# Two long attentions: sums from paired key tiles, values by even and odd key tiles in four column tiles, stores awaited a group later

**Profiler page.** One profiled execution on the slowest core, in us unless ns is written; L12 is line 12 of the kernel. 1 busy time (PEld: TensorE's weight loads), 2 busy tenths in 40 slices (PEclk: granted clock), 3 DMA queues, 4 the chain that ended last, 5 costly groups with the idle time before them and its releaser, 6 DMA issues. The chain is left out here.

```text
span 6093.6 us, 115896 instructions
## 1 busy us (share of the span) xinstructions
PE 5255.4 (86%) x37854; PEld 3675.7 (60%) x37854; DVE 2653.1 (44%) x5586; ACT 1860.5 (31%) x3748; POOL 1349.5 (22%) x2221
## 2 busy tenths in 40 slices
PE   8699889983899999858988799999997878748995
PEld 6466445542777777645674455555555766627774
DVE  4355556652111111143653566666664545630003
ACT  3255335530111111022531344444443213401111
POOL 1444322223100000023431211111112213531001
PEclk9799989996999999978799899999998988879997
DMA  7899545542221221144642555555554226524444
GB/s 256 242 267 266 169 126 130 130 110 65 94 98 70 98 78 63 65 148 113 122 112 95 142 132 133 133 133 133 134 134 119 86 88 128 130 65 150 156 153 132
DMA packets 725440, 791.81 MB, mean 130 GB/s; under 512 B 278588, under 2 KB 543168, under 8 KB 717072
## 3 DMA queue, kind: packets, MB, share of 16 engines
q1 hardware_dynamic: 655424, 608.19, 37.8%
q0 software_dynamic: 58080, 160.35, 8.8%
q10 hardware_dynamic: 11760, 21.11, 1.0%
HBM read 586.81 MB, written 202.62 MB: 130 GB/s over the span
## 5 line engine op out<-in xcount | busy, mean ns | idle before, releaser
L1560 DVE TENSOR_REDUCE rec_nmax<-rec_S 112x1 f32<-112x1024 f32 x512 | 627.2, 1225 | 392.8 <-PE rec_S L1443 384.1
L2495 PE MATMUL exp_ring<-exp_hT,exp_w 128*128 128x280 f32 x3072 | 731.8, 400 | 12.7 <-DVE exp_hT L2556 7.9
L2480 PE MATMUL exp_ring<-exp_xT,exp_w 128*128 128x280 f32 x3072 | 732.3, 401 | 4.5 <-DVE exp_o L2572 3.4
L2495 PEld LDWEIGHTS exp_ring<-exp_hT,exp_w 128*128 128x128 f32 x3072 | 581.2, 190 | 158.2 <-DVE exp_hT L2556 9.9
L2480 PEld LDWEIGHTS exp_ring<-exp_xT,exp_w 128*128 128x128 f32 x3072 | 585.2, 191 | 147.5 <-issue 4.5
L1520 ACT ACTIVATE rec_PT<-rec_ST 128x896 f32<-128x896 f32 x512 | 469.5, 917 | 426.2 <-PE rec_ST L1466 426.2
L1479 PE MATMUL rec_O<-rec_PT,rec_V 128*32 128x224 f32 x4096 | 487.0, 359 | 0.6 <-ACT rec_W L1530 0.6
L1482 PE MATMUL rec_O<-rec_PT,rec_ones 128*32 128x224 f32 x4096 | 487.0, 359 | 0.0
L1465 PE MATMUL rec_ST<-rec_Q,rec_K 96*128 96x224 bf16 x2048 | 440.5, 262 | 0.0
L1466 PE MATMUL rec_ST<-rec_Q,rec_K 98*128 98x224 bf16 x2048 | 439.0, 261 | 0.0
L1443 PE MATMUL rec_S<-rec_K,rec_Q 96*112 96x512 bf16 x1024 | 330.4, 404 | 5.1 <-DVE rec_nmax L1560 5.1
(11 more groups left out here) (375 smaller groups left out, 9953.5 us busy)
## 6 DMA issues: line engine op xcount, KB each, us to landing
exp_w<-in_w SPq DMA_DIRECT2D x64, 1024.0 KB, 9.1
rec_K<-scr_pk_h SPq DMA_DIRECT2D x192, 256.0 KB, 4.4
exp_w<-in_fc SPq DMA_DIRECT2D x32, 1024.0 KB, 8.7
exp_w<-in_pj SPq DMA_DIRECT2D x32, 1024.0 KB, 13.5
rec_K<-scr_pk_m SPq DMA_DIRECT2D x128, 256.0 KB, 4.2
rec_rows<-scr_pv SPq DMA_DIRECT2D x64, 512.0 KB
xat_K<-scr_ck_h SPq DMA_DIRECT2D x96, 187.5 KB, 3.5
rec_K<-scr_pk_l SPq DMA_DIRECT2D x64, 256.0 KB, 5.2
```

What stands on the lines that cost most here:

```text
L1560: nc.vector.tensor_reduce(nmax[i][:, a:a + 1], S[:, :, 0:ncb], mybir.AxisListType.XY, ALU.max, negate=True).then_inc(max_done.sem, 1)
L2480: ins = nc.tensor.matmul(bank[:, :hc], w1s[:, c, f * 128:(f + 1) * 128], xT[:, c, s * hc:(s + 1) * hc], start=(c == 0), stop=(c == C - 1))
L2495: ins = nc.tensor.matmul(bank[:, :hc], w2s[:, f, c * 128:(c + 1) * 128], hT[:, f, s * hc:(s + 1) * hc], start=(f == 0), stop=(f == FC - 1))
```

**Starting point.**

| | kernel before |
|---|---|
| median of three runs | 6091.99 us |
| the profiled execution: its own time | 6095.15 us |
| its span | 6093.6 us |
| TensorE matmul busy | 5255.4 us (86%) |
| VectorE busy | 2653.1 us (44%) |
| ScalarE busy | 1860.5 us (31%) |
| GpSimd busy | 1349.5 us (22%) |
| `rec`, four groups of TensorE: `S`, `ST` (two lines), values of `O`, sums of `O` | 330.4, 440.5 + 439.0, 487.0, 487.0 us |

**Computes.**

```python
# xat: 750 keys
scores = jnp.einsum('nqhd,nkhd->nhqk', q, k) / jnp.sqrt(jnp.float32(EMBED))
attn = jax.nn.softmax(scores, axis=-1)
out = jnp.einsum('nhqk,nkhd->nqhd', attn, v).reshape(N, L, EMBED)
...
# rec: p = 2 past states of 1024 keys
rscores = jnp.einsum('bhsd,pbhtd->pbhst', rq, rk) * SCALE
rattn = jax.nn.softmax(rscores, axis=-1)
rctx = jnp.einsum('pbhst,pbhtd->pbhsd', rattn, rv)
```

**Patch.** In both stages GpSimd now adds `PT` of the first half of the key tiles to that of the second half, into a new tile `PS` (`pair_up`, twice per pair of heads), and the product with ones runs over `PS`, so over half as many tiles. The four column tiles of `O`, which held values and sums of two heads, now hold the values of two heads for even and for odd key tiles, in columns 0 to 223, and the sums likewise in columns 224 to 447. ScalarE copies `O` in two instructions of 64 partitions by 448, and GpSimd's two sorting copies become two additions (even plus odd). TensorE's loop takes two quarters at a time: scores, turned scores, turned scores, scores, rows of the maxima, values, values. ScalarE issues its exponentials ahead of the copies of the maxima, and GpSimd waits for the store of a group of heads one group later.

```diff
--- before.py
+++ after.py
@@ -1284,7 +1284,9 @@
     nt = nk // kt
     ncb = nk // 2
     halves = [list(range(0, 4)), list(range(4, nt))]
-    quarter = [halves[0][:2], halves[0][2:], halves[1][:len(halves[1]) // 2], halves[1][len(halves[1]) // 2:]]
+
+    third = [[0, 1], list(range(2, nt - 2)), [nt - 2, nt - 1]]
+    n2 = nt // 2
     GB = 2
     NP = 2 * GB
     steps = npast * B * HG // GB
@@ -1298,9 +1300,10 @@
         V = [r.sb(f"V{u}", [kt, nt, 4, HD]) for u in range(GB)]
         ones = r.sb("ones", [kt, HD])
         PT = [[r.sb(f"PT{w}{i}", [kt, nt, T]) for i in range(2)] for w in range(2)]
+        PS = [[r.sb(f"PS{w}{i}", [kt, n2, T]) for i in range(2)] for w in range(2)]
         nmax = [r.sb(f"nmax{i}", [TP, NA]) for i in range(2)]
         shift = [r.sb(f"shift{i}", [TP, NA, 2], BF16) for i in range(2)]
-        W = [r.sb(f"W{w}", [128, T]) for w in range(2)]
+        W = [[r.sb(f"W{w}{x}", [64, 2 * T]) for x in range(2)] for w in range(2)]
         val = [r.sb(f"val{w}", [128, T]) for w in range(2)]
         tot = [r.sb(f"tot{w}", [128, T]) for w in range(2)]
         inv = r.sb("inv", [128, T])
@@ -1315,11 +1318,12 @@
         v_made = Flow(r.sem("v_made"), 1, GB)
         by_pair = lambda name, k: Flow(r.sem(name), k, NP)
         s_done, max_done, st_done, exp_done = (by_pair(s, 4) for s in ("s_done", "max_done", "st_done", "exp_done"))
+        paired = by_pair("paired", 2)
         cast_done, shift_done, row_done, row_out = (by_pair(s, 2) for s in ("cast_done", "shift_done", "row_done", "row_out"))
-        av_done, o_out, sorted_out = by_pair("av_done", 1), by_pair("o_out", 1), by_pair("sorted_out", 2)
+        av_done, o_out, sorted_out = by_pair("av_done", 1), by_pair("o_out", 2), by_pair("sorted_out", 2)
         inv_done = Flow(r.sem("inv_done"), 2, GB)
         norm_done, out_free = (Flow(r.sem(s), 1, GB) for s in ("norm_done", "out_free"))
-        out_stored = [r.event(f"out_stored{w}", 16, False) for w in range(GB)]
+        out_stored = [Flow(r.sem(f"out_stored{w}"), 16, 1, False) for w in range(GB)]
         block = ctx.enter_context(nc.Block())
 
         def ok(first, last):
@@ -1375,7 +1379,7 @@
                 pool.wait_ge(ones_set, u + 1)
             pool.memset(ones[:, :], 1.0).then_inc(ones_set, 1)
             pool.wait_ge(ones_set, GB + 1)
-            for e in (sorted_out, out_free, v_made):
+            for e in (sorted_out, out_free, v_made, paired):
                 pool.sem_inc(e.sem, e.items * e.k)
 
             def make_v(it, G, pair=None):
@@ -1387,41 +1391,63 @@
                 pool.nop(nofuse=True)
                 nc.gpsimd.tensor_copy(V[u][:, :, :, :], rows[u][:, :, :].rearrange("p t (h d) -> p t h d", h=4)).then_inc(v_made.sem, 1)
 
-            def sort_out(it, n, made=None):
+            def sort_out(it, n, added):
                 w = n // 2 % GB
-                if made is not None:
-                    pool.wait_ge(v_made.sem, v_made.at(it, made))
+                if added:
+                    pool.wait_ge(paired.sem, paired.at(it, n + 1))
                 pool.wait_ge(o_out.sem, o_out.at(it, n))
                 pool.wait_ge(norm_done.sem, norm_done.at(it, n // 2 - 2))
                 pool.nop(nofuse=True)
                 rows_of_pair = slice(64 * (n % 2), 64 * (n % 2) + 64)
                 pool.wait_ge(sorted_out.sem, sorted_out.at(it, n, 0))
                 pool.nop(nofuse=True)
-                nc.gpsimd.tensor_copy(val[w][rows_of_pair, :], W[n % 2][0:64, :]).then_inc(sorted_out.sem, 1)
+                nc.gpsimd.tensor_tensor(val[w][rows_of_pair, :], W[n % 2][0][:, 0:T], W[n % 2][1][:, 0:T], ALU.add).then_inc(sorted_out.sem, 1)
                 pool.wait_ge(sorted_out.sem, sorted_out.at(it, n, 1))
                 pool.nop(nofuse=True)
-                nc.gpsimd.tensor_copy(tot[w][rows_of_pair, :], W[n % 2][64:128, :]).then_inc(sorted_out.sem, 1)
+                nc.gpsimd.tensor_tensor(tot[w][rows_of_pair, :], W[n % 2][0][:, T:2 * T], W[n % 2][1][:, T:2 * T], ALU.add).then_inc(sorted_out.sem, 1)
+
+            def pair_up(it, n, i, pair=None, made=None):
+                pool.wait_ge(exp_done.sem, exp_done.at(it, n, 2 * i + 2))
+                pool.wait_ge(av_done.sem, av_done.at(it, n - 2))
+                pool.wait_ge(paired.sem, paired.at(it, n, i))
+                if pair is not None:
+                    pool.wait_ge(sorted_out.sem, sorted_out.at(it, pair))
+                if made is not None:
+                    pool.wait_ge(v_made.sem, v_made.at(it, made))
+                pool.nop(nofuse=True)
+                nc.gpsimd.tensor_tensor(PS[n % 2][i][:, :, :], PT[n % 2][i][:, 0:n2, :], PT[n % 2][i][:, n2:nt, :], ALU.add).then_inc(paired.sem, 1)
 
             def store_out(it, G):
                 w = G % GB
                 pool.wait_ge(norm_done.sem, norm_done.at(it, G))
                 pool.nop(nofuse=True)
                 pool.dma_start(out[bass.ds((it * GB + G) * 128, 128), :], o_sb[w][:, :]).then_inc(out_stored[w].sem, 16)
-                pool.wait_ge(out_stored[w].sem, it * 16 + ((G // GB) * 16 + 16))
+
+            def free_out(it, G):
+                pool.wait_ge(out_stored[G % GB].sem, out_stored[G % GB].at(it, G // GB))
                 pool.sem_inc(out_free.sem, 1)
 
             def body(it, first, last):
                 have = ok(first, last)
                 for n in pairs(last):
+                    if have(n - 1):
+                        pair_up(it, n - 1, 1)
                     if have(n - 2):
-                        sort_out(it, n - 2, n // 2 if n % 2 == 0 and have(n) else None)
+                        sort_out(it, n - 2, have(n - 1))
                     if n % 2 == 1 and have(n + 1):
                         make_v(it, n // 2 + 1, n - 2 if have(n - 2) else None)
+                    if have(n):
+                        made = (n + 1) // 2 if n % 2 == 0 or have(n + 1) else None
+                        pair_up(it, n, 0, n - 2 if have(n - 2) else None, made)
+                    if n % 2 == 0 and have(n - 6):
+                        free_out(it, (n - 6) // 2)
                     if n % 2 == 0 and have(n - 4):
                         store_out(it, (n - 4) // 2)
 
             make_v(0, 0)
             each(pool, body)
+            for w in range(GB):
+                pool.wait_ge(out_stored[w].sem, out_stored[w].at(steps - 1, 0))
 
         @block.tensor
         def _(pe):
@@ -1472,32 +1498,40 @@
                     if n % 2 == 0:
                         pe.wait_ge(v_made.sem, v_made.at(it, n // 2))
                     pe.wait_ge(o_out.sem, o_out.at(it, n - 1))
-                pe.wait_ge(exp_done.sem, exp_done.at(it, n, 3 if j < 2 else 4))
+                if j < 3:
+                    pe.wait_ge(exp_done.sem, exp_done.at(it, n, 3 if third[j][-1] < 4 else 4))
+                    pe.nop(nofuse=True)
+                    for t in third[j]:
+                        for i in range(2):
+                            row = 32 * i + 64 * (t % 2)
+                            nc.tensor.matmul(O[row:row + 32, 0:T], V[u][:, t, 2 * (n % 2) + i, :], PT[n % 2][i][:, t, :],
+                                             start=(t < 2), stop=(t >= nt - 2), skip_group_check=True)
+                    return
+                pe.wait_ge(paired.sem, paired.at(it, n))
                 pe.nop(nofuse=True)
-                for t in quarter[j]:
+                for t in range(n2):
                     for i in range(2):
-                        nc.tensor.matmul(O[32 * i:32 * i + 32, 0:T], V[u][:, t, 2 * (n % 2) + i, :], PT[n % 2][i][:, t, :],
-                                         start=(t == 0), stop=(t == nt - 1), skip_group_check=True)
-                    for i in range(2):
-                        ins = nc.tensor.matmul(O[64 + 32 * i:96 + 32 * i, 0:T], ones[:, :], PT[n % 2][i][:, t, :],
-                                               start=(t == 0), stop=(t == nt - 1), skip_group_check=True)
-                if j == 3:
-                    ins.then_inc(av_done.sem, 1)
+                        row = 32 * i + 64 * (t % 2)
+                        ins = nc.tensor.matmul(O[row:row + 32, T:2 * T], ones[:, :], PS[n % 2][i][:, t, :],
+                                               start=(t < 2), stop=(t >= n2 - 2), skip_group_check=True)
+                ins.then_inc(av_done.sem, 1)
 
             def body(it, first, last):
                 have = ok(first, last)
                 for n in pairs(last):
-                    for j in range(4):
+                    for i in range(2):
                         if have(n + 1):
-                            scores(it, n + 1, j)
-                        if j == 1 and have(n):
-                            rows_of_max(it, n, 1)
-                        if j == 3 and have(n + 1):
-                            rows_of_max(it, n + 1, 0)
+                            scores(it, n + 1, 2 * i)
                         if have(n):
-                            scores_T(it, n, j)
```

(16 more changed lines are left out.)

**Outcome.** Change in run time: -0.47%.

| | before | after |
|---|---|---|
| median time | 6081.05 us (20 runs) | 6053.22 us (20 runs) |
| the profiled execution's span | 6093.6 us | 6064.9 us |
| values of `O`, first to last matmul, `rec` | 1217.4 us, 9.51 per pair of heads | 1187.7 us, 9.28 per pair |
| the same, `xat` | 485.9 us, 7.59 per pair | 477.5 us, 7.46 per pair |
| TensorE matmul / VectorE / GpSimd busy | 5255.4 / 2653.1 / 1349.5 us | 5005.1 / 2947.9 / 2203.1 us |

The ratio of after to before is 0.9953, with a 95% interval from 0.993 to 0.9975: a small gain, 28 us by the medians, where 162 us were forecast. The stages are told from the first to the last matmul of the values, divided by 128 and 64 pairs of heads.

What follows compares the result with a forecast made beforehand. The prediction took TensorE to bound both stages: 6092 us, less 199 (150 in `rec`, 49 in `xat`), plus 37 coming back at the score buffer `S`, gives 5930 us, with a range of 5870 to 6010.

Steps and rivals of the forecast that it cites:

- TensorE bounded both stages: In `rec` and `xat`, TensorE sets the pace: busy 1217 of 1218 us and 485 of 486 us.
- GpSimd's work fits, so nothing more ends on the path: Per pair of heads, GpSimd's two 2.08 us additions make about 6.5 us of work, within 8.6; sums are wanted later.
- two changes of tile shape less: On TensorE, two entries and exits per pair of heads instead of four, in both stages: 0.38 us less per pair.
- Fewer steps for the sums: On TensorE, 16 steps per pair become 8 and 4 in `rec` (0.79 us less); 12 become 6 and 4 in `xat`.
- the chain: At `S`, score product through maximum to next scores: 2.0 to 2.25 us, against 2.1 left by TensorE; 37 us back in all.
- ScalarE's second copy: On ScalarE, the added second copy fits too, so it adds nothing to the path.
- The rival named in the forecast: GpSimd's additions take 3.5 us and pace `rec`, about 6100 us; chances 0.05 for within 0.5%, 0.04 for slower.

**Why the prediction was wrong.**

**TensorE bounded both stages: right.** The forecast took it for the limit of both attentions, the context stage (`xat`) and the past-state stage (`rec`). It was busy for 1217 of 1218 us in the past-state stage and 485 of 486 in the context stage. Taking work from it shortened them as soon as nothing else stood in the way: with only the new order of its instructions (and ScalarE's) in the kernel before, 6072.55 us became 5901.3.

**GpSimd's work fits, so nothing more ends on the path: this is the step that failed.** GpSimd had room, and an addition took the 2.08 us that the forecast took for it. But the forecast asked only whether the sums would be ready in time and whether GpSimd would keep pace. It did not ask what VectorE does while an addition runs. VectorE's cast of two maxima, 0.17 us in the kernel before, is held until GpSimd's addition ends: one cast started at 4001.64, 0.17 us after an addition had started, and ended at 4003.58, 0.03 us after that addition's end. The maximum behind it came late, the one score buffer stayed full, and TensorE stood for 1.12 us. Over the past-state stage 256 casts took 219.1 us, 0.86 us each, and TensorE's idle time before score matmuls, put down to the maxima, was 145.9 us.

The main cause of the measured outcome is this hold, and it is worth 213 to 223 us, 213 where each kernel is compared with the runs of before beside it (ratios 0.9602 and 0.9953). With the cast and the subtraction of the changed kernel made by three small reductions, which ran at 0.15 to 0.16 us under the same additions, the time fell from 6053.22 to 5829.82 us; a pair of heads in the past-state stage took 8.06 us instead of 9.28, in the context stage 6.53 instead of 7.46. With VectorE's code left alone and GpSimd's additions cut to one key tile (0.66 us each; most of the softmax sums are then left out), the time was 5841.53 us. The change lost some 220 us of a gain of about 250 (6081.05 to 5829.82), and kept 28.

The Trainium skill, "SBUF — State Buffer", section "SBUF: two separate sides", states a rule for such a hold: one pair of SBUF ports is shared by VectorE and GpSimd as an exclusive lock, and a VectorE operation in a two-port mode, or with two SBUF inputs while the GpSimd instruction reads SBUF, is blocked for as long as a GpSimd instruction that came first has it. By that rule the cast (float32, SBUF to SBUF) and the subtraction can be held and the maxima, read from PSUM, can not: the trace agrees, with casts of up to 2.04 us and subtractions of up to 2.07 us, and no maximum in the past-state stage over 1.23 us. The runs show the hold itself, not the ports. What it delayed behind it came from the one score buffer.

**The additions alone cost nothing.** With them alone in the kernel before, the time did not move (6078.86 us, ratio 1.0004, 95% interval 0.9974 to 1.0034). There the casts kept a median of 172 ns, none of 256 started under an addition, and VectorE still waited for scores behind a cast that GpSimd's copy of the values had held. In the changed kernel 196 of 256 start under an addition, and the median is 794 ns. Additions follow an exponential and casts follow a maximum, and the new order seems to bring the two together; that was read from the traces, and whether the shorter pair has a part in it stays open.

**TensorE's saving was sized too low.** The forecast counted 0.38 us per pair of heads for two changes of tile shape less, 73 us over both stages. The new order alone (TensorE's with ScalarE's) gave 171 us; per pair 1.03 us in the past-state stage and 0.63 in the context stage. The forecast counted one exit and entry in each half of a pair, 0.19 us. It missed that with the transposes of the maxima between them the turned scores had started 0.76 us after the scores, where now the values start 0.53 us after them, the second entry of 0.09 us included. In the context stage less came of it: three of four stretches from scores to scores are mostly 1.56 us there, with 0.05 us from the end of a maximum to the next scores, so they wait for the score buffer. Without the hold the kernel took 5829.82 us, 100 us below the forecast and below its range too: two errors of opposite sign, of which the missed hold was the larger.

**Fewer steps for the sums: as forecast in the context stage, about half of it in the past-state stage.** Sums over half as many tiles were to give 0.79 us per pair in the past-state stage and 0.39 in the context stage. Between the kernel before with the new order alone and the changed kernel with no cast held, the pairs fell by 0.42 us (8.48 to 8.06) and 0.43 us (6.96 to 6.53). In the past-state stage scores then follow each other by 2.05 us over the turned scores and by 1.91 us over the values. The 1.91 us are the chain from one score product over its maximum to the next: scores at 4004.29, their maximum from 4004.92 to 4006.14, the next scores at 4006.20. TensorE alone would take an estimated 1.8 us there (0.53 to the values, six steps of 0.197, 0.10 to leave), so some 0.1 us of each half goes into this wait, 0.2 us per pair. The forecast had put the chain at 2.0 to 2.25 us (its terms add up to 2.21 at most), with a handover of 0.1 to 0.3 us where 0.06 was measured. VectorE's reciprocals, 0.85 us each, stand in that chain in every second pair: one stretch over the turned scores is then 2.43 us instead of 2.05, another estimated 0.2 us per pair. Together these make up about the missing 0.37 us; the forecast had taken 0.25 us per pair off for both. Neither was tried by itself. ScalarE's second copy of 0.54 us cost nothing that these traces show.

**The rival named in the forecast** was that GpSimd's additions would run slower beside a busy VectorE and set the pace. It went the other way round: the additions kept 2.08 us (at most 2.33), and GpSimd was busy for 849 of 1190 us in the past-state stage, 6.6 us per pair, where the forecast had about 6.5.

**What to carry to other kernels.**

Before work goes to an idle GpSimd, list VectorE's instructions in that stage that cast from SBUF to SBUF or have two SBUF inputs: each can last as long as the GpSimd instruction that it meets, however small it is, so ask what stands in line behind it. The profile before does not warn of it: the casts took 0.17 us there and VectorE was 67% busy. Afterwards the mean and the longest duration of such a small group show it. Where the operation can't be moved, the same result from one-input reductions, or shorter GpSimd instructions, took 223 and 212 us back here.

**What the runs showed of the hardware.**

- A tensor_reduce from SBUF to SBUF of two or four elements per partition, float32 to bfloat16 or back, took 0.154 to 0.161 us, all 768 of them in the past-state stage; 576 of these started under a running GpSimd addition. The cast that it replaced took up to 2.04 us. A reciprocal of 128 by 112 is not held either: in the kernel after, one at 4012.72 took 0.84 us, inside an addition that ran from 4011.28 to 4013.36.
- A hold also goes the other way, and the start times do not tell which of the two is held: in the kernel with VectorE's small reductions, GpSimd's addition of 64 by 224 took 1.42 us from 3999.61 on, where 0.65 is usual, while VectorE's two-input multiplication, started under it at 4000.15, took its usual 0.37 us. Why is open.
- GpSimd's float32 addition of two SBUF inputs took 2.08 us for 896 elements per partition and 0.66 us for 224, so by an estimate about 2.1 ns for one more element ((2.08 - 0.66) / 672) and some 0.18 us that do not depend on the size.
- With two small transposes behind the score matmuls, the next product started 0.53 us after the scores where it was the values on 32-column tiles, and 0.76 us after them where it was the turned scores on 128 columns.
